# Wider relation products, queries formed in the scores pass, and an attention pass in a new order, in a graph network of 50,000 nodes

### Which function is being tuned?

```python
# layer 0: two relational convolutions (8 relations) with layer norms
out = gelu(layer_norm(x, ln1_g, ln1_b))
out = rgcn(out, src, dst, edge_attr, W1, root1, b1, N)
out = gelu(layer_norm(out, ln2_g, ln2_b))
out = rgcn(out, src, dst, edge_attr, W2, root2, b2, N)
x = out + identity

def rgcn(x, src, dst, edge_attr, W, root, bias, num_nodes):
    for r in range(8):
        msg = msg + (x @ W[r])[src] * edge_attr[:, r][:, None]
    return segment_sum(msg, dst, num_nodes) + x @ root + bias

# layer 1: attention over the edges, 8 heads of 16 (x here is the normalised, rectified "h")
Q, K, V = (x @ Wq + bq), (x @ Wk + bk), (x @ Wv + bv)
attn = sum(Q[dst] * K[src], -1) * scale + edge_bias[edge_type]
a = segment_softmax(attn, dst)
out = segment_sum(a[..., None] * V[src], dst) @ Wo + bo
x = layer_norm(x + out, g1, be1)
x = layer_norm(x + gelu(x @ W1 + b1) @ W2 + b2, g2, be2)
```

### What was edited?

It has three parts. In both convolutions, four relations of one column are now one 128 x 512 product (`low`, `high`, two buffers each) instead of two columns of two relations; ScalarE scales relations 0, 1 and 2, GpSimd adds relations 1 and 2 in two operations, and VectorE adds relations 3 to 7, in two stages with other work between them. The second convolution no longer forms queries: it forms keys and values for two columns at a time and writes one table, and the scores pass loads h, transposes it and forms the queries on TensorE. In the attention pass VectorE masks the running sums (`ends`) before the product with Wo; h and the bias bo are added to that product by TensorE (an identity product and a 3-row bfloat16 bias product), where GpSimd added bo to h and VectorE added h to the product; the norm reads this sum from PSUM; and every engine's stages have new lags and a new order. The norm's statistics also have a semaphore of their own (`taken`).

```diff
 class Relations:
-    GROUPS = ((2, 4), (4, 6), (6, 8))
+    HALF = RELATIONS // 2
+    ORDER = (3, 4, 5, 6, 7)
...
-        self.scaled_ps = w.ps("scaled_ps", [P, 2, 2, D])
-        self.y_ps = [w.ps(f"y_ps{h}", [P, 2, 2, D]) for h in range(len(self.GROUPS))]
+        self.low_ps = [w.ps(f"low_ps{k}", [P, self.HALF, D]) for k in range(2)]
+        self.high_ps = [w.ps(f"high_ps{k}", [P, self.HALF, D]) for k in range(2)]
...
+    def add_asides(self, pool, at):
...
+        pool.tensor_tensor(message, message, self.aside[0][at.s][:, :, :], ALU.add).then_inc(*self.pool_m.did("second"))
+        pool.wait_ge(*self.pool_m.after(at, "second"))
+        pool.tensor_tensor(message, message, self.aside[1][at.s][:, :, :], ALU.add).then_inc(*self.pool_m.did("third"))
...
+    def free_since(self, pe, at, c, part):
+        if c >= 2:
+            pe.wait_ge(*self.dve_m.after(at, f"part{c - 2}_{part}"))
+        elif at.has(1):
+            pe.wait_ge(*self.dve_m.after(at.back(1), f"part{c + 2}_{part}"))
...
+        for k in range(2):
+            self.free_since(pe, at, c + k, self.HALF - 1)
+            pe.matmul(self.low_ps[k][:, :, :], self.rows_t[at.s][:, c + k, :], self.weights[:, 0:self.HALF, :],
+                      start=True, stop=True).then_inc(*self.pe_y.did(f"low{c + k}"))
...
+        for k in range(2):
+            self.free_since(pe, at, c + k, RELATIONS - 1)
+            pe.matmul(self.high_ps[k][:, :, :], self.rows_t[at.s][:, c + k, :], self.weights[:, self.HALF:RELATIONS, :],
+                      start=True, stop=True).then_inc(*self.pe_y.did(f"high{c + k}"))
...
+        for k in range(2):
+            act.wait_ge(*self.pe_y.after(at, f"low{c + k}"))
+            act.activation(self.starts[at.s][:, c + k, :], self.low_ps[k][:, 0, :], ACT.Copy,
+                           scale=at.field(self.g, c + k, 0)).then_inc(*self.act_r.did(f"start{c + k}"))
+            for r in (1, 2):
+                last = act.activation(self.aside[r - 1][at.s][:, c + k, :], self.low_ps[k][:, r, :], ACT.Copy,
                                       scale=at.field(self.g, c + k, r))
+            last.then_inc(*self.act_r.did(f"aside{c + k}"))
...
-                batches(g.turns, (lambda at: r.add_up(dve, at), 3), (conv, 3, 1),
-                        (lambda at: r.add_relations(dve, at), 0), (stats, 3, 1),
+                batches(g.turns, (lambda at: r.add_relations(dve, at, 0), 0), (lambda at: r.add_up(dve, at), 3), (conv, 3, 1),
+                        (lambda at: r.add_relations(dve, at, 2), 0), (stats, 3, 1),
...
 def second_convolution
...
+                def heads(at, c):
...
+                    wide_bias.start(pe, kv_ps[:, 0:n, :].rearrange("p b f -> p (b f)"))
+                    for k in range(n):
+                        last = pe.matmul(kv_ps[:, k, :], h_t[at.s][:, c + k, :], wide[:, :], start=False, stop=True,
+                                         skip_group_check=True)
+                    last.then_inc(*pe_q.did(f"kv{c}"))
...
 def edge_scores (TensorE, new)
...
+                def turn(at):
+                    pe.wait_ge(*got_h.after(at))
+                    if at.has(2):
+                        pe.wait_ge(*act_h.after(at.back(2), "h_t"))
+                    transpose_rows(pe, g, at, h_ps[at.s % 2], h[at.s]).then_inc(*pe_h.did("h_ps"))
+
+                def queries(at):
+                    pe.wait_ge(*act_h.after(at, "h_t"))
+                    if at.has(2):
+                        pe.wait_ge(*act_q.after(at.back(2), "q_end"))
+                    rows_times(pe, at, q_ps[at.s % 2], h_t[at.s], weight[:, :], q_bias).then_inc(*pe_q.did("q_ps"))
...
+                batches(turns, (turn, 0), (queries, 1))
...
 def attend
...
-                batches(g.turns, (message, 0), (fetch, 0, 1), (with_bo, 1, 1), (lambda at: norm_y.root(pool, at), 4, 1), (with_offset, 6, 1),
-                        (lambda at: norm_z.root(pool, at), 7, 1), (with_gain, 8, 1), (lambda at: norm_x.root(pool, at), 10, 1))
+                batches(g.turns, (lambda at: norm_z.root(pool, at), 9, 1), (message, 0), (with_offset, 6, 1),
+                        (lambda at: norm_y.root(pool, at), 6, 1), (with_gain, 9, 1), (lambda at: norm_x.root(pool, at), 10, 1),
+                        (fetch, 1, 1))
...
+                    out = o_ps(at)[:, 0:at.n, :].rearrange("p b f -> p (b f)")
+                    bo_added.start(pe, out)
+                    pe.matmul(out, g.ident[:, :], rows, start=False, stop=False, skip_group_check=True)
                     for j in range(at.n):
-                        last = pe.matmul(o_ps[:, j, :], heads_t[at.s][:, j, :], wo_sb[:, :], start=True, stop=True)
+                        last = pe.matmul(o_ps(at)[:, j, :], heads_t[at.s][:, j, :], wo_sb[:, :], start=False, stop=True,
+                                         skip_group_check=True)
...
-                batches(g.turns, (tails, 0, 1), (times_w2, 5, 1), (turn_heads, 0, 1), (turn_y, 4, 1), (times_wo, 1, 1), (times_w1, 4, 1))
+                batches(g.turns, (times_wo, 5, 1), (turn_y, 7, 1), (times_w1, 7, 1), (tails, 2, 1), (turn_heads, 2, 1),
+                        (times_w2, 7, 1))
...
-                batches(g.turns, (relu, 10, 1), (scale_z, 7, 1), (scale_y, 4, 1), (copy_heads, 1, 1),
-                        (copy_y, 5, 1), (gelu, 5, 1))
+                batches(g.turns, (relu, 11, 1), (scale_z, 9, 1), (copy_y, 7, 1), (copy_heads, 3, 1), (gelu, 7, 1),
+                        (scale_y, 6, 1))
...
+                        last = dve.tensor_scalar(ends[at.s][:, j, :], total, at.field(g, j, END), None, ALU.mult)
+                    last.then_inc(*dve_e.did("ends"))
...
-                        dve.scalar_tensor_tensor(pre_y[at.s][:, j, :], o_ps[:, j, :], at.field(g, j, END), h_in[at.s][:, j, :],
-                                                 ALU.mult, ALU.add).then_inc(*dve_y.did(f"pre_y{j}"))
...
-                batches(g.turns, (add_up, 0), (add_tails, 0, 1), (lambda at: norm_x.make_shift(dve, at), 9, 1), (add_h, 2, 1),
-                        (make_x, 8, 1), (lambda at: norm_z.make_shift(dve, at), 6, 1), (stats_y, 2, 1),
-                        (lambda at: norm_y.make_shift(dve, at), 3, 1), (stats_z, 5, 1), (stats_x, 8, 1),
-                        (lambda at: norm_y.aggregate(dve, at), 2, 1), (lambda at: norm_z.aggregate(dve, at), 5, 1),
-                        (lambda at: norm_x.aggregate(dve, at), 8, 1), (lambda at: norm_y.add_eps(dve, at), 2, 1),
-                        (lambda at: norm_z.add_eps(dve, at), 5, 1), (lambda at: norm_x.add_eps(dve, at), 8, 1))
+                batches(g.turns, (make_x, 10, 1), (shift_x, 11, 1), (stats_x, 10, 1), (shift_z, 9, 1), (stats_y, 6, 1),
+                        (moments(norm_x), 10, 1), (moments(norm_y), 6, 1), (add_up, 0), (take_ends, 0),
+                        (take_split_ends, 3, 1), (stats_z, 8, 1), (shift_y, 6, 1), (moments(norm_z), 8, 1))
```

More of the change, by code:

```diff
@@ L449, in relu @@
                 act.wait_ge(*dve_b.after(at.back(SLOTS), "both"))
-                act.wait_ge(*second.measured.after(at.back(SLOTS), "stats"))
+                act.wait_ge(*second.taken.after(at.back(SLOTS), "stats"))
             first.apply(act, at, h[at.s], rows[at.s], ACT.Relu)
@@ L1072, in scaled @@
             if at.has(2):
-                act.wait_ge(*self.dve_m.after(at.back(2), f"part{B - 1}_2"))
+                act.wait_ge(*self.dve_m.after(at.back(2), f"part{B - 1}_{self.ORDER[0]}"))
             if at.has(SLOTS):
[L1075 to L1079, removed]
+                act.wait_ge(*self.pool_m.after(at.back(SLOTS), "third"))
+        for k in range(2):
[4 more added lines that the diff above has]
+                last = act.activation(self.aside[r - 1][at.s][:, c + k, :], self.low_ps[k][:, r, :], ACT.Copy,
                                       scale=at.field(self.g, c + k, r))
-            last.then_inc(*self.act_r.did(f"{name}{c}"))
+            last.then_inc(*self.act_r.did(f"aside{c + k}"))
     def clear(self, dve):
@@ L1085, in clear, with add_relations @@
         dve.wait_ge(self.cleared, 1)
[L1087 to L1103, removed]
+    def add_relations(self, dve, at, c):
+        for rel in self.ORDER:
+            for k in range(2):
+                j = c + k
+                message = self.messages[at.s][:, j, :]
+                if rel == self.ORDER[0]:
+                    so_far = self.starts[at.s][:, j, :]
+                    dve.wait_ge(*self.act_r.after(at, f"aside{j}"))
+                else:
+                    so_far = message
+                    dve.wait_ge(*self.dve_m.after(at, f"part{j}_{rel - 1}"))
+                if rel < self.HALF:
+                    product = self.low_ps[k][:, rel, :]
+                else:
+                    product = self.high_ps[k][:, rel - self.HALF, :]
+                    if rel == self.HALF:
+                        dve.wait_ge(*self.pe_y.after(at, f"high{j}"))
```

(14 more changed lines are left out.)

297 lines of the change are left out of this document (156 added, 141 removed).

### What does the profiler show before the change?

How to read it: one execution, slowest core, us unless ns; L and a number is a source line. 1 busy time by engine, 2 the same in 40 slices (tenths; PEclk the granted TensorE clock), 3 DMA queues, 4 the chain that set the end, 5 groups by cost and what they waited for, 6 DMA issues and landing times. The chain is left out here.

```text
span 9137.9 us, 111803 instructions
## 1 busy us (share of the span) xinstructions
PE 6157.9 (67%) x25210; PEld 3832.4 (42%) x25210; DVE 6659.7 (73%) x24434; ACT 3717.1 (41%) x9243; POOL 5218.1 (57%) x5059
## 2 busy tenths in 40 slices
PE   4455555488887999999000666666999899966400
PEld 1222222377775666665000455453555444434200
DVE  9988888599997777776466777775666699977500
ACT  0133433244443555554221455554555455544300
POOL 0188888455554545542673666665444466657677
PEclk9877777799998999998555777777999999978755
DMA  0133333433332444444563444444666466667533
GB/s 11 33 110 109 111 109 108 72 99 100 99 98 94 163 160 166 166 162 149 175 202 102 129 132 135 134 130 137 193 190 192 153 209 210 209 200 252 194 105 103
DMA packets 1095132, 1280.37 MB, mean 140 GB/s; under 512 B 274430, under 2 KB 690620, under 8 KB 1094348
## 3 DMA queue, kind: packets, MB, share of 16 engines
q1 hardware_dynamic: 965484, 992.88, 33.9%
q0 software_dynamic: 128992, 280.35, 10.5%
HBM read 600.33 MB, written 672.43 MB: 139 GB/s over the span
## 5 line engine op out<-in xcount | busy, mean ns | idle before, releaser
L352 POOL DMA_INDIRECT unit_a_rows<-h,src_of_edge x400 | 388.3, 971 | 467.2 <-DVE unit_a_sums L338 368.1
L1101 DVE SCALAR_TENSOR_TENSOR second_messages<-second_y_ps,record,second_messages 128x128 f32<-128x128 f32 x2000 | 551.2, 343 | 98.5 <-PE second_y_ps L1058 98.4
L850 PE MATMUL sort_at_ps<-sort_free,sort_hi_t 128*128 128x400 f32 x800 | 489.9, 705 | 163.9 <-DVE sort_place L778 163.9
L1058 PE MATMUL second_y_ps<-second_weights,second_rows_t 128*128 128x256 f32 x2400 | 585.1, 381 | 0.0
L1058 PE MATMUL first_y_ps<-first_weights,first_rows_t 128*128 128x256 f32 x2400 | 559.5, 383 | 0.4 <-DVE first_messages L1101 0.4
L1101 DVE SCALAR_TENSOR_TENSOR first_messages<-first_y_ps,record,first_messages 128x128 f32<-128x128 f32 x2000 | 533.9, 342 | 0.6 <-DVE first_messages L1101 0.4
L1058 PEld LDWEIGHTS second_y_ps<-second_weights,second_rows_t 128*128 128x128 f32 x2400 | 450.7, 191 | 77.5
L1058 PEld LDWEIGHTS first_y_ps<-first_weights,first_rows_t 128*128 128x128 f32 x2400 | 448.3, 190 | 79.6 <-DVE first_messages L1101 21.4
L1026 POOL TENSOR_TENSOR second_messages<-second_messages,second_aside 128x512 f32<-128x512 f32 x100 | 153.7, 1537 | 559.8 <-DVE second_messages L1101 559.1
L352 POOL DMA_INDIRECT unit_b_rows<-unit,src_of_edge x400 | 405.3, 1013 | 115.4 <-issue 114.5
L352 POOL DMA_INDIRECT evolved_rows<-scaled,src_of_edge x400 | 398.9, 997 | 122.0 <-issue 113.8
(11 more groups left out here) (506 smaller groups left out, 19620.7 us busy)
## 6 DMA issues: line engine op xcount, KB each, us to landing
x_h<-second_x_h SPq DMA_DIRECT2D x100, 512.0 KB, 4.2
keys_values<-second_qkv SPq DMA_DIRECT2D x100, 512.0 KB, 5.6
sums_wide<-unit_a_sums SPq DMA_DIRECT2D x100, 384.0 KB, 2.4
z_by_node<-sort_out SPq DMA_DIRECT2D x100, 258.0 KB, 3.8
sort_rows<-in_x SPq DMA_DIRECT2D x100, 256.0 KB, 3.0
first_own<-embedded SPq DMA_DIRECT2D x100, 256.0 KB, 3.7
sums_a<-first_sums SPq DMA_DIRECT2D x100, 256.0 KB
z<-first_out SPq DMA_DIRECT2D x100, 256.0 KB, 2.5
```

Source lines behind the costliest of these rows:

```text
L352: pool.indirect_dma_start(out=slots[at.s][:, j, 0:width], out_offset=None, in_=table[:, :], in_offset=bass.IndirectOffsetOnAxis(ap=numbers ...
L850: pe.matmul(at_ps[j % 2][:, :], hi_t[at.s][:, j, :], free[j % 2][:, :], start=True, stop=False)
L1058: last = pe.matmul(self.y_ps[h][:, k, :, :], self.rows_t[at.s][:, c + k, :], self.weights[:, a:b, :], start=True, stop=True, skip_group_ch ...
L1101: dve.scalar_tensor_tensor(message, self.y_ps[h][:, k, rel - a, :], at.field(self.g, j, rel), so_far, ALU.mult, ALU.add).then_inc(*self.dv ...
```

### How fast was the old version?

| | before |
|---|---|
| median of 3 runs | 9131.01 us (9130.03 to 9134.44) |
| profiled execution, own time | 9139.67 us |
| its span | 9137.9 us |
| PE busy (TensorE) | 6157.9 us, 67% |
| DVE busy (VectorE) | 6659.7 us, 73% |
| ACT busy (ScalarE) | 3717.1 us, 41% |
| POOL busy (GpSimd) | 5218.1 us, 57% |
| mean granted TensorE clock | 0.834 |

### What was predicted before the run?

The prediction took VectorE to bound the first convolution, TensorE the second, GpSimd's gathers the scores, and no full engine the attention pass; gains of 70 + 140 + 180 - 10 = 380 us gave 8750 us, between 8630 and 8890.

### What happened to the run time?

Slower: a run takes 7.9% more time than it did.

| | before | after |
|---|---|---|
| median | 9132.4 us (4 runs, 9130.0 to 9134.4) | 9849.7 us (4 runs, 9847.6 to 9856.7) |
| ratio, 95% interval | | 1.0787, 1.0768 to 1.0806 |
| span of the profiled execution | 9137.9 us | 9845.5 us |
| first convolution, first to last running sum | 1056 us | 1259 us |
| second convolution, first to last running sum | 1419 us | 2121 us |

The kernel is 7.9% slower. Passes don't overlap, so the span can be summed by pass: +203.5 (first convolution) + 702.5 (second) + 4.3 (scores) - 160.7 (attention) - 42.0 (between the passes: 45.9 gained between the last running sum of the second convolution and the first gather of the scores, 3.9 lost elsewhere) = +707.6 us, the difference of the spans. The attention pass and the scores did about what was forecast; the whole loss, and more, lies in the two convolutions.

What follows compares the result with a forecast made beforehand.

Steps and rivals of the forecast that it cites:

- the next wall: First convolution: TensorE's 9.5 us a batch, not shortened by the change, was to limit the pass after VectorE.
- VectorE at 76 doesn't step in: Second convolution: VectorE, busy 76 of 100 us, was not to become the limit when TensorE loses products.
- have room: First convolution: ScalarE, 47 of 100 us busy, and GpSimd, 57, were to take the extra relation.
- 70 were counted: First convolution: forecast gain of 70 us, from fewer VectorE additions, held back by TensorE and coarser buffers.
- 140 were: Second convolution: forecast gain of 140 us, from 128 us of query, key and value products and some bias products.
- the 107 us: First convolution: most that VectorE could save by losing 400 of 2400 relation additions, 0.27 us each.
- 180 us were counted: Attention pass: forecast gain of 180 us, with half of VectorE's 326.0 us wait perhaps returning.
- What was to come back as waits on TensorE: Attention pass: half of VectorE's 326.0 us wait for GpSimd's root might return, as TensorE gets more work at clock 0.75.
- the estimate of 80: Attention pass: VectorE's masking was to cost about 80 us, replacing the 111.7 us addition of h.
- 10 were counted: Scores pass: bias set-up was to cost perhaps 10 us, with the query products hidden behind GpSimd's gathers.
- The strongest way to slower: Attention and both convolutions: TensorE at low clock, 14 us an attention batch, plus convolution stalls, about 9220 us; slower had chance 0.03.
- coarser relation buffers: Both convolutions: in the named slower case, coarser buffers for the relation products were to stall TensorE; no separate size given.

### Why was the prediction wrong?

**The main cause.** The prediction forecast 8750 us, 380 us faster, and gave slower a chance of 0.03; the kernel took 9850 us, 718 us slower. The cause is the new order of VectorE's stages in the two convolutions: it put the first half of the relation additions right behind the norm's shift, and the running sums and conv rows between the halves, while the orders of ScalarE and TensorE still fitted the old place. With this order on the narrow products of before (and, in the second convolution, TensorE's root product one stage later, as the change has it and the order needs), the first convolution took 1285 us and the second 2127 us (1056 and 1419 before, 1259 and 2121 with the whole change). With the whole change and this order, but four stages of ScalarE and TensorE moved so that VectorE no longer waits on a queue that waits on VectorE, they took 1016 and 1309 us and the kernel 8804 us, inside the forecast's range of 8630 to 8890: the work saved was priced roughly right, and the waits that the order makes were left out. Undoing the order alone gave 1222 and 1497 us: in the first convolution the coarse products then cost most of what the order had cost (below).

**The step that failed.** The prediction took each convolution's new time from the engine that would be busiest: in the first VectorE loses 400 of its 2400 relation additions until TensorE, at 9.5 us a batch, is "the next wall", and in the second TensorE loses products and "VectorE at 76 doesn't step in". These terms come from busy shares, and in the changed kernel's convolutions no busy share set the time: VectorE is busy for 80 of 100 us in the first convolution and 50 in the second, TensorE for 77 and 65. The diff showed that stages of VectorE changed places, and the prediction priced the work in them and not the places. The second convolution has one buffer for the root product (own rows times root weight), so TensorE waits with it for VectorE's conv rows, which read the last one, and everything that TensorE and ScalarE have queued behind it waits too. Moving the conv rows behind the first additions made this a ring of 21 us a batch: TensorE's wait for them rose from 55.0 to 693.2 us. With only this ring cut (the root product and ScalarE's GELU of the own rows moved to the back of their queues) the pass took 1313 us, 13 us a batch.

**ScalarE and GpSimd "have room" for the extra relation.** By busy share they had: 47 and 57 of 100 us in the first convolution. But ScalarE works in its own order, and after the change it stood idle 598.9 us ahead of applying the norm, waiting for VectorE's shift, with the scalings that VectorE needed queued behind. It had stood idle there before, too, for 486.1 us, but then VectorE made running sums and conv rows meanwhile. An engine at half load was the one that VectorE waited for: 237.4 us for the scalings, 2.4 us a batch. Applying the norm behind the scalings took the first convolution from 1259 to 1016 us with no work removed.

**The second convolution's ring is lengthened by the clock.** TensorE waits 7 us in it and then runs at 1.2 GHz, the lower of its two levels. The granted clock (third number from the end) is 0.50 at the end of the wait and in the products behind it:

```profile
4303.00:4306.40 3.40, 0.00 (x0) 0.00 (x0) 3.18 (x12) 0.00 (x0) 3.40 (x1) 0.50 0.00 0
4306.40:4312.00 5.60, 5.57 (x16) 3.83 (x17) 0.00 (x0) 1.16 (x3) 4.16 (x5) 0.50 0.12 35
```

Between 4313 and 4320 us it is 1.00 again. The bias product ahead of the root product took 0.58 us at 0.50, and 0.39 us at 1.00 in the run that took 1313 us in this pass; the root product took 2.08 against 1.16 us. The clock follows the stall: with the ring the granted clock is 0.80 in the stretch read, with the root product and the GELU moved 1.00.

**The gains of the convolutions were overstated, too.** With the four stages moved the first convolution gains 39 us, where 70 were counted, and the second 110 us, where 140 were. TensorE was not the wall that the prediction put in the first: VectorE was, at 99 of 100 us, with TensorE at 92. But VectorE's busy time in the pass fell only from 1034 to 1001 us. Most of the 107 us went to a new block: VectorE's addition of eps to the variances takes a median of 1025 ns in this run, and 1028 ns in the change as timed, in place of 170 ns. It ends with GpSimd's second addition of a relation, which is new. In one batch of the changed kernel's first convolution GpSimd's addition goes from 2313.46 to 2314.73 and VectorE's operation, which has 4 elements a partition, from 2313.72 to 2314.75. That is 0.86 us a batch, 86 us in the pass, against 107 us saved. Of the 101 in the pass 96 were long like this one, and each of these ended within 0.03 us behind a GpSimd operation. On the narrow products, with one GpSimd addition, it took 170 ns in the new order of VectorE too; no run took the block away by itself. The Trainium skill's page "SBUF — State Buffer", section "SBUF: two separate sides", says that a VectorE operation in a two-port mode or with two SBUF inputs and a GpSimd operation share one pair of ports by an exclusive lock, held for the whole instruction by whichever started first; the trace agrees, VectorE's end standing 0.02 us behind GpSimd's. That the addition of eps runs in such a mode no run here shows. In the second convolution TensorE's busy time fell by 155 us (1362 to 1207), about as forecast, but its idle time rose from 57 to 102 us: some 92 us of it now stand between the moved root product and the transposes of h, which by the code wait for ScalarE's GELU of the own rows.

**The attention pass came out near its forecast.** 180 us were counted and 161 came. The wait for GpSimd's root of the last norm fell from 326.0 to 2.7 us, as forecast. What was to come back as waits on TensorE came as busy time of VectorE: in the pass its idle time fell by 263 us and its busy time rose by 102 (868 to 971), to 97 of 100 us. The masking of the running sums costs 170.6 us, twice the estimate of 80, and more than the addition of h that it replaced (111.7 us). Its median is 275 ns, but 83 of the 400 took about 1290 ns, and each of these ended within 0.09 us behind a GpSimd operation: about 84 us of its cost are the same kind of block, and without them some 86 us would be left, near the estimate. That the 180 us came out so near is in part luck, since what came back was not what was forecast.

**The scores** cost 4 us more, where 10 were counted: the gathers set the pass, as forecast. Not counted at all were 45.9 us gained between the second convolution and the scores.

**The strongest way to slower** that was named put TensorE at the low clock in the attention pass, together with "coarser relation buffers" as a stall of TensorE in both convolutions. With VectorE's order undone, the coarse products (512 columns each, two buffers) did make the first convolution slow (1222 us): VectorE then waits 1.7 us a batch for the second pair's scalings and products, on average. So in the first convolution either half of the change costs time without the other: the order without the coarse products 229 us, the coarse products without the order 167 us, both together 203 us, and both with the norm moved gain 39 us. The low clock in the attention pass did not come: the granted clock rose from 0.75 to 0.94.

What stays open: how much of the 161 us in the attention pass is the new lags and how much the addition on TensorE was not tried apart, and neither block behind GpSimd was taken away.

### What carries over to other kernels?

When a diff moves a stage in one engine's order, walk one batch through all engines before any sum of busy times: for each wait, ask what the waiting engine has queued behind it, and what the engine that releases it now does first. Where a buffer has a single copy, its release point is part of the order; a move of the releasing stage moves everything that is queued behind the next writer. A new order on one engine can cost more than it saves without the matching moves on the others: here four moved stages were worth 1046 us of 9850. Check the moved stages in turn: the root product alone, moved without the GELU that waits for it, left the second convolution at 1673 us, and with it 1313.

### What did the runs show of the hardware?

A VectorE operation on 4 elements a partition took 1028 ns in place of 170 ns while a GpSimd operation on 512 elements a partition ran, and ended with it. In the attention pass 83 of 400 VectorE operations on 128 elements a partition took about 1290 ns in place of 275 ns and ended within 0.09 us behind a GpSimd operation. Such an operation can cost as much as its neighbour on the other engine.
